# Split expert weights stored in scratch and used by all 16 expert passes, in a fused attention, linear-attention and mixture-of-experts kernel

### What does this kernel compute?

```python
x = x + cross_attention(layernorm(x), ctx_768)       # 4 x 256 rows, 4096 keys, 16 heads of 64
x = x + linear_attention(layernorm(x))               # a gated recurrence over the rows
h = layernorm(x)
...
for e in range(8):                                   # top 2 of 8 experts, computed densely
    mask = (idx == e)
    h1 = silu(einsum('tkd,hd->tkh', xs, w1[e]) + b1[e])
    x2 = einsum('tkh,dh->tkd', h1, w2[e]) + b2[e]
    x3 = einsum('tkd,hd->tkh', xs, w3[e]) + b3[e]
    y = y + sum(x2 * x3 * mask[:, :, None], axis=1)
z = silu(xt @ sw1.T) * (xt @ sw2.T) @ sw3.T
x = x + y + z
```

### Which lines change?

- A scratch tensor `we_split` in DRAM holds each expert's weights as high and low parts. It is filled in quads 1 to 12: 48 pieces of 128x256, four in a quad. SP loads a piece, ACT rounds it at t = 3, 6, 10 or 14, POOL subtracts, SP stores both parts and only then loads the next piece into the same tile.
- All 16 expert passes load split weights (four slots) and use three fp32r passes. The rows of the first half are split too (ACT, POOL), and the hidden activations of X = 0 to 7 go through ACT and POOL as those of X = 8 to 15 did. `weights_hi` and `weights_lo` are gone.
- Recurrence steps from J = 12 on alternate between two PSUM banks; before, those from J = 16 on did.

```diff
-        vb_bank = lambda J: 4 if J < STEPS else 4 + J % 2
+        vb_bank = lambda J: 4 if J < EARLY or J % 2 == 0 else 1 if J < STEPS else 5
...
+        PIECES = 6 * E
+        PIECE_PLACES = 4
+        first_piece = lambda it: PIECE_PLACES * (it - 1)
+        PIECE_HI, PIECE_LO = {3: 0, 6: 1, 10: 2, 14: 3}, {3: 0, 6: 1, 10: 2, 14: 3}
...
+            def next_piece(it, place):
+
+                n = first_piece(it) + place
+                if it < 1 or n > PIECES:
+                    return
+                if n > 0:
+                    e, k = (n - 1) // 6, (n - 1) % 6
+                    sp.wait_ge(piece_lo_done, n)
+                    sp.dma_start(we_split[e, :, 0, k, :], piece_hi[:, :].bitcast(F32)).then_inc(piece_st, 16)
+                    sp.dma_start(we_split[e, :, 1, k, :], piece[:, :]).then_inc(piece_st, 16)
+                    sp.wait_ge(piece_st, 32 * n)
+                if n < PIECES:
+                    sp.dma_start(piece[:, :], d["we"][n // 6, :, n % 6 // 2, n % 2, :]).then_inc(piece_in, 16)
...
                 if not final:
                     sp.wait_ge(q_ps, 2 * it + 2)
                     load_wq(of_next(3), 1)
+                next_piece(it, 0)
...
                     load_wk(of_next(3), 1)
                     sp.wait_ge(v_ps, 8 * it + 8)
                     load_wv((g + 1) % NG)
+                next_piece(it, 1)
                 if g == NG - 2 and b < nb - 1:
                     renew(0)
...
                 if it:
                     sp.wait_ge(out_ps, 2 * it)
                     load_wo(of_next(1), 1)
+                next_piece(it, 2)
                 if g == NG - 2 and b < nb - 1:
                     renew(1)
+                sp.wait_ge(s_ps, 2 * (it * PER + 12))
+                next_piece(it, 3)
...
-            def load_expert(X, landed):
-                sp.dma_start(raw_of(X), d["we"][expert_of(X)].rearrange("p a t n -> p (a t) n")).then_inc(landed, 16)
+            def load_expert(X):
+                sp.dma_start(split_of(X).bitcast(F32), we_split[expert_of(X)]).then_inc(landed_in(X), 16)
...
-                    pe.wait_ge(m_done, J if J <= STEPS else J - 1)
+                    pe.wait_ge(m_done, J if J <= EARLY else J - 1)
...
-            def product(X, a, m, src, src_split, bank):
-                if X < E:
-                    passes = [(raw_of(X), src, t) for t in range(2)]
-                else:
-                    passes = [(w, x, t) for w, x in ((hi_of(X), src_split[:, 0, :, :]), (lo_of(X), src_split[:, 0, :, :]),
-                                                     (hi_of(X), src_split[:, 1, :, :])) for t in range(2)]
+            def product(X, a, m, x_split, bank):
+                w_split = split_of(X)
+                passes = [(w, x, t) for w, x in ((0, 0), (1, 0), (0, 1)) for t in range(2)]
...
             def second_layer(X):
                 k = op_index[2, X]
-                if X < E:
-                    pe.wait_ge(h_ready, 2 * X + 2)
-                else:
-                    pe.wait_ge(hl_ready, 2 * (X - E) + 2)
+                pe.wait_ge(hl_ready, 2 * X + 2)
...
@@ ACT, quad(), between the drain of a K job and the seeding for the next step @@
                     renew_hi(t)
+                    if t in PIECE_HI and piece_number(it, PIECE_HI[t]) is not None:
+                        act.wait_ge(piece_in, 16 * (piece_number(it, PIECE_HI[t]) + 1))
+                        act.activation(piece_hi[:, :], piece[:, :], ACT.Copy).then_inc(piece_hi_done, 1)
                     if s < NC - 1:
                         if job is not None and s > 0:
                             wait_drained(act, it, t, 0)
                         act.wait_ge(p_ready, 2 * T + 1)
                         seed(banks[0], NM[:, :, :])
                         weights(t + 1, 0)
...
@@ DVE @@
-            weights_lo(8)
...
-            weights_lo(9)
...
-                if 10 <= X + 2 < NX:
-                    weights_lo(X + 2)
...
@@ POOL, quad(), behind the additions of step t @@
+                    if t in PIECE_LO and piece_number(it, PIECE_LO[t]) is not None:
+                        pool.wait_ge(piece_hi_done, piece_number(it, PIECE_LO[t]) + 1)
+                        pool.tensor_tensor(piece[:, :].bitcast(F32R), piece[:, :], piece_hi[:, :].bitcast(F32), ALU.subtract).then_inc(piece_lo_done, 1)
...
+                if J == 44:
+                    pool.wait_ge(wt_hi, 1)
+                    pool.tensor_tensor(wTs[0][:, 1, :, :], wT[0][:, :, :], wTs[0][:, 0, :, :].bitcast(F32), ALU.subtract).then_inc(wt_lo, 1)
...
+            hidden_lo(0)
             for X in range(4):
                 for s in range(3):
                     step(3 * STEPS + 4 + 3 * X + s)
+                hidden_lo(X + 1)
                 add_to_y(X)
```

More of the change, by code:

```diff
@@ L40, in program @@
         x1, ident = top["x1"], top["ident"]
+        we_split = nc.dram_tensor("we_split", (8, P, 2, 6, DM), F32).ap()
         NR = nb * RT
@@ L54, in program @@
         norm_tiles = lambda x: [("st6" + x, [P, NR, 6], F32), ("mv" + x, [P, NR, 2], F32), ("rs" + x, [P, NR], F32)]
-        (w4, bd, rope, t1, t2, gate, uT, dect, qr, kk, vh, vl, M, qm, selvr, ow, vecs, u, seq, sely, dl, dec, gb, *st_a) = room(
+        (w4, bd, rope, t1, t2, gate, uT, dect, qr, kk, vh, vl, M, qm, selvr, ow, vecs, u, seq, sely, dl, dec, gb, wmT, *st_a) = room(
             ("w4", [P, 4, 2, DM], F32), ("bd", [P, 2, 2, 2, P], F32), ("rope", [P, 2, W], F32), ("t1", [P, 2, W], F32),
@@ L60, in program @@
             ("ow", [P, 2, DM], F32), ("vecs", [P, 3, DM], F32), ("u", [P, NR, DM], F32), ("seq", [P, W], F32),
-            ("sely", [P, 4, 32], F32), ("dl", [P, 2], F32), ("dec", [P, 2], F32), ("gb", [P, 2], F32), *norm_tiles("a"))
+            ("sely", [P, 4, 32], F32), ("dl", [P, 2], F32), ("dec", [P, 2], F32), ("gb", [P, 2], F32), ("wmT", [2 * E, 2, W], F32), *norm_tiles("a"))
         yT = uT
         selv = qm[:, 0:4, :].rearrange("p a n -> p (a n)").rearrange("p (e c) -> p e c", e=16)
[L64 to L68, removed]
+        last_slot, wTs0, zs, lg, cand, sc2, hot, mx, sm, wm = room(
+            ("last_slot", [P, 2, 6, DM], F32R), ("wTs0", [P, 2, 2, W], F32R), ("zs", [P, 2, W], F32),
+            *[(x, [P, HR, E], F32) for x in ("lg", "cand", "sc2", "hot")], ("mx", [P, HR], F32), ("sm", [P, HR], F32), ("wm", [P, HR, 2 * E], F32))
+        *_, wT1, wTs1, yacc1 = room(("spare", [P, 60 * 256], F32), ("wT1", [P, 2, W], F32), ("wTs1", [P, 2, 2, W], F32R), ("yacc1", [P, 2, W], F32))
         sb("below", [P, 102 * 256])
-        V, KH1, KL1, PR, acc, accf, wo, qh, ql, amx, nmx, diag, NM, ones_r, Ou, Otn, zero, warm, st6, mv, rs = room(
+        V, KH1, KL1, PR, acc, accf, wo, qh, ql, amx, nmx, diag, NM, ones_r, Ou, Otn, zero, warm, st6, mv, rs, piece, piece_hi = room(
             ("V", [P, NC * KT, QH * DH], F32), ("KH1", [P, NC, CH], F32R), ("KL1", [P, NC, CH], F32R), ("PR", [P, 3, 2, 2, ROWS], F32),
@@ L75, in program @@
             ("NM", [P, 2, ROWS], F32), ("ones_r", [P, P], F32R), ("Ou", [P, ROWS], F32), ("Otn", [P, ROWS], F32),
-            ("zero", [P, 1], F32), ("warm", [P, 1], F32), *norm_tiles(""))
+            ("zero", [P, 1], F32), ("warm", [P, 1], F32), *norm_tiles(""), ("piece", [P, DM], F32), ("piece_hi", [P, DM], F32R))
         KH, KL = [KH0, KH1], [KL0, KL1]
-        we, = room(("we", [P, 3, 6, DM], F32))
-        wel, gw, iota, sw12, sw3, be, hT, hTs, wT0, yacc0, t3, bc, zs, zT, lg, cand, sc2, hot, mx, sm, wm, wmT, *st_bc = room(
-            ("wel", [P, 3, 6, DM], F32R), ("gw", [P, 2, E], F32), ("iota", [P, E], F32), ("sw12", [P, 2, 2, W], F32), ("sw3", [P, 4, DM], F32),
+        we, gw, iota, sw12, sw3, be, hT, hTs, wT0, yacc0, t3, bc, zT, *st_bc = room(
+            ("we", [P, 3, 2, 6, DM], F32R), ("gw", [P, 2, E], F32), ("iota", [P, E], F32), ("sw12", [P, 2, 2, W], F32), ("sw3", [P, 4, DM], F32),
             ("be", [P, E, 3, 2], F32), ("hT", [P, 2, 2, W], F32), ("hTs", [P, 2, 2, W], F32R), ("wT0", [P, 2, W], F32),
-            ("yacc0", [P, 2, W], F32), ("t3", [P, 2, 2, W], F32), ("bc", [P, 2, 2, W], F32), ("zs", [P, 2, W], F32), ("zT", [P, 4, W], F32),
-            *[(x, [P, HR, E], F32) for x in ("lg", "cand", "sc2", "hot")], ("mx", [P, HR], F32), ("sm", [P, HR], F32),
-            ("wm", [P, HR, 2 * E], F32), ("wmT", [2 * E, 2, W], F32), *norm_tiles("b"), *norm_tiles("c"))
+            ("yacc0", [P, 2, W], F32), ("t3", [P, 2, 2, W], F32), ("bc", [P, 2, 2, W], F32), ("zT", [P, 4, W], F32),
+            *norm_tiles("b"), *norm_tiles("c"))
         st_b, st_c = st_bc[0:3], st_bc[3:6]
-        wT, yacc = [wT0, wT1], [yacc0, yacc1]
+        wT, wTs, yacc = [wT0, wT1], [wTs0, wTs1], [yacc0, yacc1]
         bo = acc[:, 0, 0, :]
@@ L200, in program @@
         sw_in, g_in, s3_in, be_in = sem("sw_in"), sem("g_in"), sem("s3_in"), sem("be_in")
-        we_in, wl_in, bc_in = [sem(f"we_in{i}") for i in range(3)], [sem(f"wl_in{i}") for i in range(3)], [sem(f"bc_in{i}") for i in range(2)]
```

(103 more changed lines are left out.)

### What does the profiler show before the change?

The page is one execution under the profiler, slowest core; times in us unless marked ns, Lnnn a source line. Parts: engine busy times, 40 slices in busy tenths (PEclk is TensorE's granted clock), DMA queues, the critical chain, the costliest instruction groups (busy, mean ns, idle before and its releaser), DMA issues.

```text
span 2095.8 us, 47653 instructions
## 1 busy us (share of the span) xinstructions
PE 2009.4 (96%) x19694; PEld 1487.8 (71%) x19694; DVE 1558.3 (74%) x2006; ACT 1238.2 (59%) x1583; POOL 1422.9 (68%) x677
## 2 busy tenths in 40 slices
PE   6999999999999999999999999999999987779998
PEld 5777777777777777777777777777777743335466
DVE  6677777877777778777777787777777748887757
ACT  5666667766666677666666776666666662111333
POOL 3777777777777777777777777777777735633227
PEclk9999999999999999999999999999999999889999
DMA  6301011201010112010101120101010110212222
GB/s 180 82 12 29 14 44 29 64 14 30 14 29 14 44 29 64 14 29 14 29 14 44 29 64 14 30 14 29 14 29 4 51 36 2 75 44 83 76 63 69
DMA packets 46180, 81.95 MB, mean 39 GB/s; under 512 B 7152, under 2 KB 29168, under 8 KB 45584
## 3 DMA queue, kind: packets, MB, share of 16 engines
q1 hardware_dynamic: 45968, 78.90, 13.8%
HBM read 73.83 MB, written 5.05 MB: 38 GB/s over the span
## 4 chain that ended last, share of the span: by engine, by line
PE 80%; DVE 12%; issue 5%; POOL 2%; ACT 1%; DMA 0%; SPq 0%; POOLq 0%; DVEq 0%; ACTq 0%
PE ps L511 19%; PE ps L503 16%; PE ps L477 12%; PE ps L466 11%; PE ps L495 7%; PE ps L683 6%; DVE amx L1344 4%; DVE Otn L1366 2%; PE ps L457 1%; POOL qm L1833 1%; DVE V L1329 1%; PE ps L526 1%; PE ps L663 1%; DVE KL L1325 1%; PE ps L561 1%
## 5 line engine op out<-in xcount | busy, mean ns | idle before, releaser
L1896 POOL TENSOR_TENSOR acc<-acc,PR 128x1024 f32<-128x1024 f32 x472 | 1132.3, 2399 | 353.9 <-ACT PR L1205 314.7
L1344 DVE TENSOR_REDUCE amx<-ps 128x2 f32<-128x1024 f32 x512 | 623.4, 1218 | 192.4 <-PE ps L495 186.8
L1205 ACT ACTIVATE PR<-ps 128x1024 f32<-128x1024 f32 x512 | 518.9, 1020 | 206.6 <-PE ps L503 206.6
L511 PE MATMUL ps<-PR,V 128*64 128x256 f32 x4096 | 500.7, 386 | 0.3 <-ACT PR L1205 0.3
L511 PEld LDWEIGHTS ps<-PR,V 128*64 128x64 f32 x4096 | 271.6, 137 | 165.5 <-issue 29.2
L1060 ACT ACTIVATE ps<-NM 128x1024 f32<-128x1024 f32 x231 | 236.6, 1026 | 203.0 <-DVE V L1329 176.4
L477 PE MATMUL ps<-wv,C 64*128 64x256 f32 x4608 | 315.9, 281 | 1.2
L477 PEld LDWEIGHTS ps<-wv,C 64*128 64x128 f32 x4608 | 305.8, 187 | 12.0 <-issue 4.3
L503 PE MATMUL ps<-qh,KH 64*128 64x256 f32 x2048 | 311.2, 297 | 0.8 <-ACT ps L1060 0.7
L466 PE MATMUL ps<-C,wk 64*128 64x512 f32 x2304 | 305.3, 392 | 2.5 <-DVE wk L1624 1.5
L503 PE MATMUL ps<-ql,KH 64*128 64x256 f32 x2048 | 293.1, 280 | 0.0
(11 more groups left out here) (206 smaller groups left out, 1924.8 us busy)
## 6 DMA issues: line engine op xcount, KB each, us to landing
wk<-wk_split SPq DMA_DIRECT2D x60, 192.0 KB, 3.3
wv<-wv_split SPq DMA_DIRECT2D x30, 384.0 KB, 4.8
bc<-wm_rows SPq DMA_DIRECT2D x32, 256.0 KB, 4.3
we<-in_we SPq DMA_DIRECT2D x10, 768.0 KB, 4.5
craw<-in_ctx SPq DMA_DIRECT2D x28, 256.0 KB, 4.2
wq<-in_wq SPq DMA_DIRECT2D x32, 128.0 KB, 2.9
wo<-in_wo SPq DMA_DIRECT2D x64, 64.0 KB, 2.2
craw<-in_ctx SPq DMA_DIRECT2D x28, 128.0 KB, 4.2
```

Of the source, the lines that this page charges most:

```text
L511: mm = pe.matmul(psO[half(h), :], V[:, c * KT + 2 * hf + k, hd * DH:hd * DH + DH], PR[:, slot, h, k, :], start=(first and hf == 0 and k == ...
L1205: act.activation(PR[:, pr_slot(t, hf), :, :, :].rearrange("p h k n -> p (h k n)"), ps[:, bank:bank + 2, :].rearrange("p h n -> p (h n)"), ...
L1344: dve.tensor_reduce(amx[:, :, t, c], first_max(n) if pair == 0 else psG, AX.X, ALU.max).then_inc(g_max, 1)
L1896: pool.tensor_tensor(flat(acc[:, :, :, :]), flat(acc[:, :, :, :]), flat(PR[:, pr_slot(t, hf), :, :, :]), ALU.add).then_inc(acc_done, 1)
```

### How fast was the old version?

| | us |
|---|---|
| median of 3 runs | 2098.12 (2097.68 to 2098.93) |
| span of the profiled execution | 2095.8 |
| PE busy in the span | 2009.4 (96%) |
| DVE busy | 1558.3 (74%) |
| POOL busy | 1422.9 (68%) |
| ACT busy | 1238.2 (59%) |
| 1900 to 1940 (X = 0 to 3): PE busy of 40 | 40.00 |
| 1900 to 1940: DVE busy of 40 | 32.57 |
| 1960 to 1980 (norms of the second half of rows): PE, DVE busy of 20 | 15.32, 18.23 |
| 2040 to 2080 (X = 10 to 14): PE busy of 40 | 40.00 |

### What happened to the run time?

Change in run time: +1.2%.

The changed kernel takes 2121.63 us (median of 4 runs, 2120.57 to 2128.82) against 2097.90 us for the kernel before (4 runs, 2096.69 to 2098.93): ratio 1.0125, 95% interval 1.0112 to 1.0139, slower by 23.7 us. The profiled execution is the slowest of the four (span 2127.0 us, 7.2 us above the median), so a lag read from its positions can be up to that much larger than in the median run.

The account below looks back on a forecast made before the run. The prediction took PE to bound the attention and most of the expert stretch. From 2098 us it took off 9 us for the experts and added 31 us for the attention, giving 2120 us, range 2090 to 2138.

Parts of the forecast that it names:

- The wait at t = 6: Attention: ACT waits about 2.9 us for the late piece, so PE stands about 2.6 us in each of 12 quads: 31 us.
- The wait at t = 14: Attention, three quads: the context reload also puts the piece of t = 14 late, costing perhaps 5 us.
- discount of 5 us: Attention: the sum of the losses at t = 6 and t = 14 was discounted to 31 us, since queueing is estimated.
- The added work: Attention: ACT's rounding at t = 3, 10 and 14 mostly hides in its waits; at t = 6 it adds 0.4 us.
- The gain among the experts: Expert stretch: split layers are faster on PE, at most 16 us for 24 layers; with the two banks a 9 us gain.
- the norms of the second half: Around 1960 to 1980 us: DVE's norms end the waits, so a faster PE only waits longer; no separate size.
- The two PSUM banks of the recurrence: Recurrence steps alternating between two banks: a gain of about 1 us, counted within the 9 us.
- The other side of the prediction: Attention: the piece lands by 939.6, ACT doesn't wait and the whole expert gain shows, about 2087 us; faster was given 0.21.

### Why the time rose, and where the prediction was right

The main cause, shown: the pieces of expert weights that are split during the attention are requested too late. SP loads a piece only after it has stored the piece before, and in each of 12 quads that happens behind the load of the value weights, in three of them once more behind the reload of the context. ACT, in its own fixed order, then stands for the piece 15 times (39.5 us), seeds the PSUM banks late, and PE, which was busy without a break, stands 28.6 us instead of 0.7 us. Moving the first request ahead of the value weights took the time from 2121.6 to 2108.3 us, moving the other ahead of the context reload as well took it to 2091.4 us, 5.2 us under the kernel before, with all the added work still in place. In that last kernel PE executed 14710 matmuls from 100 to 1430 us, exactly as many as before the change.

**The wait at t = 6: the mechanism was right, its size was put at more than twice what it was.** The prediction laid the stores behind the value weights and the piece behind the stores, put the end of the stores 7.1 us behind the issue of the value weights, and the landing 2.9 us later. The trace has 7.2 us (957.84 to 965.06), and 2.1 us for the load. But that quad is one of the slower ones: from the issue of the value weights to the request of the piece ten of the twelve quads took 6.2 to 6.9 us, and two took 7.2 and 8.2 us. With that and the shorter load ACT waited from 0.73 to 3.08 us at t = 6, 1.5 us on average (39.5 us less 21.4 us of the three long waits, over 12), and PE about 1.1 us each time, not 2.6 us. So the term that was mis-sized is PE's stop at t = 6: one quad was read for all twelve, and 12 x 2.6 = 31 us turned out to be 13.4 us, measured by moving that one request. The 2.9 us for the load was taken from a transfer of equal size for another tile. The Trainium skill, "DMA: Bandwidth & Descriptors", section "Latency and other measured facts", lays most of a fixed cost of about 2 us on memory access; the trace is in line with that size, a piece of 128 KB landing in 2.1 us in the median and in 1.8 us at the least.

**The wait at t = 14: named, but three times too small.** The prediction put perhaps 5 us on the three quads with a context reload, and then discounted both terms together, 36 us, to 31 us. In the first of the three SP issues four context loads, then two stores, waits 2.92 us for the second store, and then 2.03 us for the piece. PE stood 4.3, 6.1 and 4.0 us in the three, 14.4 us together, and moving that request gave 16.9 us in the medians. Against what was measured the prediction had 18 us too much at t = 6 and 12 us too little at t = 14, and its discount of 5 us, given for the uncertain queueing, took off nearly all of the rest: 31 us in the sum, 13.4 + 16.9 = 30.3 us measured. That the forecast of 2120 us lies 1.6 us from the measured 2121.6 us is in good part luck.

**What the long stops cost on top was not in the prediction.** Behind them PE ran at half its clock. PE of the changed kernel around the stop in quad 2 (us, busy and count, granted clock, DMA share, GB/s):

```profile
367.40:371.70 4.30, 0.00 (x0) 0.91 0.46 135
371.70:374.00 2.30, 2.29 (x19) 0.50 0.15 35
374.00:376.00 2.00, 2.00 (x22) 0.50 0.00 0
376.00:378.00 2.00, 2.00 (x20) 0.57 0.00 0
378.00:380.00 2.00, 2.00 (x18) 1.00 0.00 0
```

PE stood 4.3 us and then worked some 6 us at a granted 0.50, which is 1.2 GHz, before it was back at 2.4 GHz; behind the other two long stops it was some 5 us each. With the first request moved, so that only the three long stops were left, PE had executed 236 matmuls fewer from 100 to 1430 us than before the change (14474 and 14710). At the 0.0899 us that one takes there (1322.99 / 14710) that is 21.2 us; 14.1 us of it is standing (1322.99 - 1308.92), so about 7 us is slower work, on average 2.4 us for each stop. Standing and slower work add up to the 21.0 us by which the span of the profiled executions fell when the other request was moved as well; the medians fell by 16.9 us, as the seven executions of that kernel spread over 7.6 us and the profiled one is the fastest. The Trainium skill, "TensorE: Matmul & The Clock Gate", section "HAM oscillation — how this bites in real kernels", describes waits for a transfer that send PE back to the slower clock, so that the work behind them starts cold; this trace agrees for the three stops of 4.00, 4.32 and 6.05 us. Behind the stops at t = 6 the granted clock stayed at 1.00, the longest (2.64 us) included.

**The added work was rightly put at nothing, except at t = 6.** There the prediction counted 0.4 us for each rounding, as it stands behind the late piece. With both requests moved 48 roundings of 0.42 us on ACT and 48 subtractions of 0.73 us on POOL, those at t = 6 included, fell into waits that were there already: ACT's waits for DVE ahead of the seeding fell from 202.4 us before the change to 187.6 us, and POOL's waits for the exponentials from 314.7 to 279.5 us.

**The gain among the experts was put at 9 us and is about 5 us.** A split layer takes 2.77 us on PE against 3.43 us in fp32, at most 16 us for 24 layers, and the prediction took about half of that and 1 us for the two banks. With both requests moved the whole kernel is 5.2 us faster than before the change (interval of the ratio 0.9966 to 0.9990, so 2 to 7 us). The parts differ from the reasoning, though. Up to the output projection of the second half of rows the experts gained 9.5 us (65.3 to 55.8 us), more than was expected with DVE as the limit. Then the norms of the second half gave back 6.5 us: from the projection to the transposes it takes 28.6 us, 22.1 us before. The prediction had only said that a faster PE would wait longer there. ACT of the changed kernel:

```profile
1982.22 0.72 ACT L1114 ACTIVATE hT<-hT,be 128x512 f32<-128x512 f32 x1 [0.54 <-DVE hT L1523]
1987.81 1.16 ACT L1119 ACTIVATE hTs<-hT 128x512 fp32r<-128x512 f32 x2 [4.86 <-PE ps L687]
1988.98 1.28 ACT L1065 ACT_TABLE_LOAD   x1
1990.27 0.20 ACT L1065 ACTIVATE rsb<-rsb 128x4 f32<-128x4 f32 x1
```

The new rounding of the hidden activations waits 4.86 us for PE's second layer of the expert before, and the square root of the norm, with its table load, stands behind it in ACT's order; DVE's norm and PE's transposes stand behind that. Putting the square roots ahead of the rounding shortened ACT's stretch from the last silu of X = 5 (the first line above) to the first copy of wT by 2.4 us, from 26.7 to 24.3 us (22.4 us before the change); the medians differ by 2.75 us, but their runs overlap, and in the profiled executions only 1.5 us of it lies among the experts. Two more things lengthen this stretch of the changed kernel. PE's granted clock is lower there (0.79 from 1981 to 2012 us, 0.96 in the stretch that answers to it before), and 12 products on the chain at 1998.16 us take 5.01 us, 2.8 us elsewhere. And DVE's two groups of norm operations take 3.85 and 4.17 us, 2.87 and 2.69 us before, while POOL works through the new subtraction and the addition behind it. How the rest divides between these two stays open. The remaining layers gained 2.6 us. The run of 216 products at the end, of layers that were split before too, is unchanged: 49.92 and 49.70 us.

**The two PSUM banks of the recurrence** were put at 1 us. From DVE's addition in the last quad (1739.75 and 1774.77 us) to a product of POOL at the end of the attention (1784.59 and 1818.80 us) the lag of the changed kernel shrinks from 35.0 to 34.2 us, but at the first expert product it is 36.2 us. No run isolates the banks, so this term stays open.

**The other side of the prediction**, no wait for the pieces and about 2087 us, did not come; the kernel with both requests moved shows what it would have been, 2091.4 us.

### What carries over to other kernels?

When background work is threaded into a full pipeline, write down for each of its transfers the time at which its request can be issued in the queue's real order, behind everything that stands ahead of it, and compare it with the time at which the consumer gets there; the busy shares of the engines say nothing of it. A consumer in a fixed order passes its wait on to everything behind it, so an early request, not a lighter one, was the cure here. And look for the rare path as carefully as for the common one: here three special quads cost 16.9 us and the twelve ordinary steps 13.4 us.

### What did the runs show that was not expected?

- A stop of PE of 4.3 us is followed by some 6 us at a granted clock of 0.50; the three stops of 4.0 to 6.1 us cost on average about 2.4 us more than the stop itself.
- Expert products right behind the long waits of the norms are slow in the same way: 12 of them took 5.01 us of the chain at 1998.16 us, 2.8 us elsewhere; the granted clock from 1995.6 to 2002.4 us was 0.50.
- The same four norm operations on DVE took 2.87 us before the change and 5.29 us with both requests moved and the square roots ahead of the rounding, where POOL ran a subtraction and an addition beside them; the cause was not isolated.
- Two stores of 128 KB behind the 768 KB of value weights were both done 4.3 to 6.3 us after the second one was issued, in the twelve quads; over all 48 issues the medians are 2.1 and 2.9 us.
